# Two-layer graph network: x's second quarter in pieces, loads reordered, a projection and several splits moved

### What is the reference?

```python
# x: (2048, 256), adj: (2048, 2048), sparse, adj > 0 where there is an edge
head = (adj > 0) / max(sqrt(count of adj > 0 in the row), 1e-12)
inc  = adj + head
x    = layernorm(x + (inc @ x) / inc.sum(-1))
type_sum = adj @ x
attn_a, attn_b = sigmoid([type_sum, x] @ Wa.T + ba), sigmoid([type_sum, x] @ Wb.T + bb)
h = x @ W_sa
scores = (h @ a_left)[:, None] + (h @ a_right)[None, :]
e = where(adj != 0, exp(-leaky_relu(scores, 0.01)), 0)
x_a = (e / (e.sum(1) + 1e-5)) @ h
x_b = adj @ (x @ W_gcnb) + b_gcnb
out = layernorm(x + sigmoid(attn_a * x_a + attn_b * x_b))
```

### What does the change do?

The second quarter of x comes in two pieces, as the first did, each split by ScalarE on its own. The first quarter of block 0 is split by VectorE (`first_hi`), and for block 0's first two quarters the first matmuls run by halves, the ones on the sign first. Loads are issued in another order and behind other waits: the fourth quarter of x goes ahead of the second half of block 2. Block 0's projection stands behind block 2's second half product. The third and fourth groups' scores are stored at pairs 8 and 12 and spread at pairs 10 and 14. Pair 4 is split ahead of the loop, and the first aggregate ahead of pair 7's exponentials. In the tail the projections of blocks 12 and 13 stand each behind one product. There are 17 warming transposes in place of 20.

```diff
+            def load_x_pieces(q):
+                a, b, c = q * QT, q * QT + QT // 2, (q + 1) * QT
+                sp.dma_start(x1[:, a:b, :], x[:, a:b, :]).then_inc(x_first[q], 16)
+                sp.dma_start(x1[:, b:c, :], x[:, b:c, :]).then_inc(x_in[q], 16)
+
             load_piece(0)
-            sp.dma_start(x1[:, 0:QT // 2, :], x[:, 0:QT // 2, :]).then_inc(x0_in, 16)
-            sp.dma_start(x1[:, QT // 2:QT, :], x[:, QT // 2:QT, :]).then_inc(x_in[0], 16)
+            load_x_pieces(0)
             load_piece(1)
-            load_x(1)
-            sp.wait_ge(direct_in[0], 16)
+            load_x_pieces(1)
+            sp.wait_ge(x_in[0], 16)
             load_part(1, 0)
-            sp.wait_ge(x_in[0], 16)
+            sp.wait_ge(direct_in[1], 16)
             load_part(0, 1)
+            sp.wait_ge(x_first[1], 16)
             load_x(2)
             sp.wait_ge(x_in[1], 16)
...
             load_part(2, 0)
             sp.wait_ge(part_in[1][0], 16)
+            load_x(3)
+            sp.wait_ge(part_in[0][1], 16)
             load_part(2, 1)
-            sp.wait_ge(part_in[0][1], 16)
-            load_x(3)
             sp.wait_ge(x_in[2], 16)
...
                 load_pair(m)
-                if m == 3:
-                    store_left(2)
-                    spread_left(2)
-                if m == 5:
-                    store_left(3)
-                if m == 6:
-                    spread_left(3)
+
+                if m in (8, 12):
+                    store_left(m // 4)
+                if m in (10, 14):
+                    spread_left((m - 2) // 4)
...
-            direct_hi(0, 0, 1)
-            first_x_to_hi()
+            x_pieces_to_hi(0)
             direct_hi(0, 1, 1)
-            x_to_hi(1)
+            x_pieces_to_hi(1)
...
                 split_hi(b + 1, 0)
-                h_to_hi(b - 2)
+                if b > 2:
+                    h_to_hi(b - 2)
                 if b + 2 < NB:
                     positives(b + 2)
+                if b == 2:
+                    h_to_hi(0)
...
             x1_to_hi(L)
+            cols_hi(4)
             relus(2)
...
                     exp_hi(m + 2)
+                if m == 4:
+                    agg_to_hi(0)
                 if m + 3 < NP:
                     exps(m + 3)
...
+            def first_hi():
+                nc.vector.tensor_copy(hi_0[0][:, quarters(0, 1), :], as_tiles(0, quarters(0, 1))).then_inc(hi0_first, 1)
...
             h_rest(L)
+            cols_lo(4)
             exp_lo(1)
...
                     sigmoid_sum(g - 1)
+                if m == 4:
+                    agg_to_lo(0)
                 if m + 3 < NP:
                     mask(m + 3)
...
-            keep_busy(20)
+            keep_busy(17)
...
                 turn(b + 1, 0)
-                project_h(b - 2)
+                if b > 2:
+                    project_h(b - 2)
                 inc_product(b, 1)
+                if b == 2:
+                    project_h(0)
                 turn_x1(b - 1)
...
                 for m in range(NP - TAIL, NP):
-                    if r == 0 and m == NP - 2:
-                        project_g(NB - GB)
-                        project_g(NB - GB + 1)
                     if r == 0:
                         exp_ready(m)
                     for j in range(2):
                         last = exp_blocks(m, j, r)
+                        if r == 0 and m == NP - 2:
+                            project_g(NB - GB + j)
```

More of the change, by code:

```diff
@@ L151, in two_layer_gnn @@
         x_pad = sem("x_pad")
-        direct_in, x0_in, xhi0_first = [sem(f"direct_in{i}") for i in range(2)], sem("x0_in"), sem("xhi0_first")
+        direct_in, hi0_first = [sem(f"direct_in{i}") for i in range(2)], sem("hi0_first")
+        x_first, xhi_first = [sem(f"x_first{q}") for q in range(2)], [sem(f"xhi_first{q}") for q in range(2)]
         posacc_done, cnt0_done, cntg0_done = sem("posacc_done"), sem("cnt0_done"), sem("cntg0_done")
@@ L442, in direct_ready @@
             def direct_ready(b, q):
-                if b == 0 and q < 2:
+                if b == 0 and q == 1:
                     act.wait_ge(direct_in[q], 16)
@@ L450, in direct_hi, with x_pieces_to_hi @@
                 nc.scalar.copy(hi_0[b][:, quarters(q, n), :], as_tiles(b, quarters(q, n))).then_inc(hi0_done[b], n)
[L452 to L456, removed]
-            direct_hi(0, 0, 1)
-            first_x_to_hi()
+            def x_pieces_to_hi(q):
+                a, b, c = q * QT, q * QT + QT // 2, (q + 1) * QT
+                act.wait_ge(x_first[q], 16)
+                nc.scalar.copy(x_hi[:, a:b, 0:D], x1[:, a:b, :]).then_inc(xhi_first[q], 1)
+                act.wait_ge(x_in[q], 16)
+                nc.scalar.copy(x_hi[:, b:c, 0:D], x1[:, b:c, :]).then_inc(xhi_done, 1)
+            x_pieces_to_hi(0)
             direct_hi(0, 1, 1)
-            x_to_hi(1)
+            x_pieces_to_hi(1)
             direct_hi(1, 0, 2)
@@ L582, in _ @@
                 g, kp = m // PG, m % PG
-                if m + 4 < NP - 1:
+                if 4 < m + 4 < NP - 1:
                     cols_hi(m + 4)
@@ L596, in _ @@
                     left_factors()
-                if kp == 4:
+                if kp == 4 and g > 0:
                     agg_to_hi(g)
@@ L644, in x_to_lo @@
                 q = first // QT
-                if q == 0:
-                    dve.wait_ge(xhi0_first, 1)
+                if q < 2:
+                    dve.wait_ge(xhi_first[q], 1)
                 dve.wait_ge(xhi_done, q + 1)
@@ L696, in direct_lo @@
             def direct_lo(b, q, n):
-                dve.wait_ge(hi0_done[b], q + n)
+                if b == 0 and q == 0:
+                    dve.wait_ge(hi0_first, 1)
+                else:
+                    dve.wait_ge(hi0_done[b], q + n - (b == 0))
                 t = quarters(q, n)
@@ L724, in _ @@
             direct_pos(0, 0, 1)
+            first_hi()
             direct_lo(0, 0, 1)
@@ L964, in direct_products @@
             def direct_products(b, q):
[L967 to L971, removed]
+                all_four, halves = slice(q * QT, (q + 1) * QT), [slice(q * QT + i * QT // 2, q * QT + (i + 1) * QT // 2) for i in range(2)]
+                first = [(k, t) for t in halves for k in ("ph", "hh")] if b == 0 and q < 2 else [("ph", all_four), ("hh", all_four)]
+                for kind, tiles in first + [("lh", all_four), ("pl", all_four), ("hl", all_four)]:
+                    if kind == "ph":
+                        pe.wait_ge(pos0_done[b], q + 1)
+                        if tiles.stop - tiles.start < QT and tiles.start == q * QT:
+                            pe.wait_ge(xhi_first[q], 1)
                         else:
                             pe.wait_ge(xhi_done, q + 1)
-                    if kind == "ph":
-                        pe.wait_ge(pos0_done[b], q + 1)
+                    if kind == "hh":
+                        if b == 0 and q == 0:
+                            pe.wait_ge(hi0_first, 1)
+                        else:
+                            pe.wait_ge(hi0_done[b], q + 1 - (b == 0))
                     if kind == "lh":
@@ L979, in direct_products @@
                         pe.wait_ge(xlo_done[q], QT)
-                    for t in range(q * QT, (q + 1) * QT):
-                        if t == QT // 2 and kind == "hh":
-                            pe.wait_ge(xhi_done, 1)
+                    for t in range(tiles.start, tiles.stop):
                         left = hi_0[b][:, t, :]
```

### What did one profiled run look like?

The page is one execution under the profiler, slowest core; times in us unless marked ns, Lnnn a source line. Parts: engine busy times, 40 slices in busy tenths (PEclk is TensorE's granted clock), DMA queues, the critical chain, the costliest instruction groups (busy, mean ns, idle before and its releaser), DMA issues.

```text
span 351.8 us, 6502 instructions
## 1 busy us (share of the span) xinstructions
PE 337.8 (96%) x2460; PEld 319.8 (91%) x2460; DVE 274.2 (78%) x478; ACT 264.4 (75%) x364; POOL 58.8 (17%) x113
## 2 busy tenths in 40 slices
PE   8898999999999999998998999999999999999992
PEld 7898999999999999987987989899999899898892
DVE  3578988888888888786678658987669976688775
ACT  4668677888888873869889849988869998497630
POOL 1317133222322222220000001100003000020012
PEclk9999999999999999999999999999999999999999
DMA  7967333353375103344733311441302623111001
GB/s 237 360 226 238 122 121 122 120 150 130 133 115 197 60 1 126 115 91 75 156 106 115 119 60 61 160 143 60 119 2 92 208 76 105 61 62 60 2 15 45
DMA packets 13662, 40.14 MB, mean 114 GB/s; under 512 B 3392, under 2 KB 5568, under 8 KB 11968
## 3 DMA queue, kind: packets, MB, share of 16 engines
q1 hardware_dynamic: 13632, 39.74, 35.6%
HBM read 37.63 MB, written 2.11 MB: 113 GB/s over the span
## 4 chain that ended last, share of the span: by engine, by line
PE 70%; DVE 12%; DMA 10%; ACT 3%; issue 2%; POOL 1%; POOLq 0%; SPq 0%; ACTq 0%; DVEq 0%
PE e_acc L937 13%; PE e_acc L939 13%; PE e_acc L938 13%; PE agg L937 6%; PE agg L938 5%; PE agg L939 5%; DMA sl_scratch<-nodecols 3%; PE e_acc L933 3%; PE agg L933 3%; DMA rows<-adj_t 3%; DVE e_lo L781 2%; PE g_out L937 2%; PE g_out L939 2%; PE g_out L938 2%; DMA rows<-adj 2%
## 5 line engine op out<-in xcount | busy, mean ns | idle before, releaser
L939 PE MATMUL e_acc<-h_hi,e_lo 128*128 128x258 f32 x256 | 72.3, 282 | 0.0
L938 PE MATMUL e_acc<-h_lo,e_hi 128*128 128x258 f32 x256 | 72.3, 282 | 0.0
L937 PE MATMUL e_acc<-h_hi,e_hi 128*128 128x258 f32 x256 | 72.2, 282 | 0.0
L937 PE MATMUL e_acc<-x_hi,blk_hi 128*128 128x256 f32 x224 | 64.2, 286 | 0.0
L939 PE MATMUL e_acc<-x_hi,blk_lo 128*128 128x256 f32 x224 | 63.0, 281 | 0.0
L938 PE MATMUL e_acc<-x_lo,blk_hi 128*128 128x256 f32 x224 | 62.8, 280 | 0.0
L781 DVE TENSOR_TENSOR e_lo<-e,e_hi 128x1024 fp32r<-128x1024 f32 x32 | 39.1, 1223 | 20.5 <-ACT e_hi L525 20.4
L937 PE MATMUL agg<-ct_hi,x_hi 128*128 128x512 f32 x128 | 50.4, 394 | 2.4 <-DVE agg_lo L787 1.4
L939 PE MATMUL agg<-ct_hi,x_lo 128*128 128x512 f32 x128 | 50.1, 392 | 0.0
L938 PE MATMUL agg<-ct_lo,x_hi 128*128 128x512 f32 x128 | 50.1, 391 | 0.0
L938 PEld LDWEIGHTS e_acc<-h_lo,e_hi 128*128 128x128 f32 x256 | 48.4, 189 | 1.1
(11 more groups left out here) (125 smaller groups left out, 653.5 us busy)
## 6 DMA issues: line engine op xcount, KB each, us to landing
c<-adj_t SPq DMA_DIRECT2D x32, 512.0 KB, 3.3
rows<-adj SPq DMA_DIRECT2D x13, 1024.0 KB, 4.8
x<-x SPq DMA_DIRECT2D x3, 512.0 KB, 6.6
rows<-adj_t SPq DMA_DIRECT2D x3, 512.0 KB, 5.8
out<-z SPq DMA_DIRECT2D x3, 512.0 KB, 3.2
rows<-adj SPq DMA_DIRECT2D x2, 512.0 KB, 6.9
sl_rows<-sl_scratch SPq DMA_DIRECT2D x4, 256.0 KB, 5.7
w_f<-w_cat SPq DMA_DIRECT2D x1, 520.0 KB, 6.1
```

The lines of the kernel that those rows point to most:

```text
L937: nc.tensor.matmul(dst, hi, mv_hi, start=start, stop=False)
L938: nc.tensor.matmul(dst, hi, mv_lo, start=False, stop=False)
L939: return nc.tensor.matmul(dst, lo, mv_hi, start=False, stop=stop)
```

### What were the times without the change?

| | |
|---|---|
| median of 3 runs | 352.76 us (352.5 to 355.59) |
| profiled execution, its span | 353.63 us, 351.8 us |
| TensorE (PE) busy | 337.8 us (96%) |
| VectorE (DVE) busy | 274.2 us (78%) |
| ScalarE (ACT) busy | 264.4 us (75%) |
| GpSimd (POOL) busy | 58.8 us (17%) |
| DMA sl_scratch<-nodecols, in the chain that ended last | 3.3% of the span |
| DMA share, 8 to 24 us | 0.93 of the 16 engines, 333 GB/s |
| granted TensorE clock | 0.998 |

### Faster or slower?

The edit cost 0.56% of the run time.

The changed kernel took 354.73 us (median of 20 executions, 352.17 to 356.78); the kernel before took 352.44 us (median of 20, 351.37 to 355.59) on the same chip. The ratio is 1.0056, with a 95% interval of 1.0032 to 1.0080: slower by about 2 us. The 20 executions of the changed kernel fall into two groups, 8 from 352.17 to 353.68 us and 12 from 354.61 to 356.78 us, and the median lies in the upper one. The profiled execution took 354.79 us, its span is 353.0 us.

What follows compares the result with a forecast made beforehand. The prediction took TensorE, busy 337.8 of 351.8 us, to bound the kernel. Its terms, -0.5 + 1.0 + 1.4 - 0.3 = 1.6 us, led from 352.76 to about 351, likeliest 350.8 us, range 348.0 to 353.3.

Steps and rivals of the forecast that it cites:

- VectorE's chain from this landing sets the start: Start: from block 2's second half landing at 17.49 us, VectorE works almost without a gap to block 1's normed rows, 39.19 us.
- moving block 0's projection trades one wait for another, for 0.2 us: Start: without the projection's 1.53 us TensorE reaches block 1's transpose at 37.9 us, waits until 39.19; gain some 0.2 us.
- the 1.4 us "on the second quarter of x": Start: TensorE's wait of 1.4 us, read as being for x's second quarter, should mostly go.
- the second half of block 2 (the half block) comes 0.5 to 1 us later: Start: x's fourth quarter goes ahead on full queues, delaying that landing 0.5 to 1 us; net loss about 0.5 us.
- the aggregate stage gains 1.0 and 1.4 us: Second layer: pair 4's earlier split removes a 1.0 us wait; moved scores' store and earlier aggregate split remove 1.4 us.
- the tail loses 0.3 us: Tail: splitting the last projections hides some aggregate wait, but the 0.4 us wait for neighbours' part grows; loss 0.3 us.
- The strongest case on the other side: Start and aggregate stage: half block and VectorE's chain 2.5 us later, one of two later waits stays; 354 us.

### Why was the prediction wrong?

Forecast was 350.8 us, between 348.0 and 353.3; measured were 354.73 us, slower instead of slightly faster.

**The main cause is the order of the loads at the start.** With all loads put back in their old order and behind their old waits and everything else of the change kept, the kernel took 350.38 us, 0.56% less than the kernel before; with the new order it takes 0.56% more. The new order costs 1.1%, about 4 us, more than all the rest of the change gains. It makes the second half of block 2 land later, at 19.98 us in the changed kernel, 16.99 with the old order in the same code, and 17.49 in the kernel before.

**That VectorE's chain from this landing sets the start: right.** From the landing to TensorE's transpose of block 1 it took 21.98 us in the kernel before, and 21.74 to 21.76 us in four variants with the change's moves, for landings from 16.99 to 19.77 us. The transpose follows the landing one for one. The chain isn't VectorE's alone, though: of the 21.70 us from 17.49 to 39.19 us it is busy for 18.43, and for 3.0 us it waits for the scales that GpSimd makes from its counts.

**That moving block 0's projection trades one wait for another, for 0.2 us: right.** The wait of 1.5 us ahead of the projection went, and one of 1.2 to 1.4 us ahead of block 1's transpose came. What is left is 21.98 - 21.75 = 0.23 us. One reading beside it was wrong: the 1.4 us "on the second quarter of x" were 1.09 us on that quarter and 0.33 us on the fourth. Nothing in the sum hangs on it.

**That the second half of block 2 (the half block) comes 0.5 to 1 us later, since the fourth quarter of x goes ahead of it: the step that failed.** It came 2.49 us later. The prediction counted only that swap, and in the kernel before the swap alone moved the landing by 1.05 us (to 18.54) and made the kernel 0.38% slower. The loads of blocks 0 and 1 and of x's third quarter, which the change puts behind later events, don't appear in the prediction, so they stood at nothing; they matter as much. With the swap undone and these left, the half block landed at 18.50, with these put back too at 16.99 us. So in the changed kernel the swap makes 19.98 - 18.50 = 1.48 and the other waits 18.50 - 16.99 = 1.51 us of the delay; x's second quarter in two pieces brings the landing 0.50 us forward (16.99 against 17.49). Each of these figures is from one trace, and two traces of one load order differed by 0.25 us.

The traces show where most of the second part goes: the queues run low. With the swap undone and the later waits left, they move 229 GB/s from 7 to 10 us; with the old waits 380 GB/s (244 in the changed kernel, 339 in the kernel before). The 0.45 MB that are missing are worth 1.2 us at 374 GB/s, an estimate from these two traces. The wait that stands directly ahead of the half block's issue is not to blame: without it the issue was 1.07 us earlier and the landing 0.2 us, which is within the spread of two traces of one load order.

By the Trainium skill's page "DMA: Bandwidth & Descriptors", section "Queues, rings and completion order", each DMA engine takes the descriptors of a ring in their order, though completion is not first in, first out. The traces fit the first half: with a quarter of x put ahead and nothing else changed, the half block landed 1.05 us later.

**What the prediction left out: TensorE's clock.** The late half block keeps VectorE from the fourth quarter's low part, TensorE waits 2.54 us, and afterwards its granted clock is 0.50 (1.2 GHz) from 27 to 29 us. TensorE's own slow transposes are only the beginning: they hand block 2 to ScalarE late, ScalarE's count of block 3 starts at 30.07 instead of 26.38 us (3.69 later, for a landing 2.49 later), and with it GpSimd's scale and VectorE's next block. With the wait filled by 20 transposes whose results nobody reads, the clock stayed at 1.00, landing to transpose fell from 23.03 to 21.76 us, and the kernel took 353.54 us, 0.34% more than the kernel before in place of 0.56%. So of the 1.1% that the new order costs, about 0.9% (3.2 us) is left when the clock doesn't fall, and the fall adds about 0.2% (0.8 us) to the median; the two intervals overlap.

It doesn't fall every time. In the variant with the half block issued earlier the profiled execution waited 2.1 us at the same place and kept 1.00. Of the changed kernel's 20 executions, 11 have a mean granted clock of 0.987 to 0.992, and they take 354.61 to 356.78 us; the other nine have 0.994 to 0.997, and eight of them take 352.17 to 353.68 us (the ninth 355.45). With the wait filled, all ten have 0.994 or more, and none takes over 354.40 us. In the execution that was traced the fall costs about 1.3 us. The medians of those eight and of the other twelve, 352.79 and 355.32 us, lie further apart than that; what else differs between them isn't shown, as only one execution was traced.

**That the aggregate stage gains 1.0 and 1.4 us: the first right, the second over-counted.** Both waits are gone from the changed kernel's profile. But the 1.4 us was read from a single execution of 353.63 us, 1.2 us above the median. In another kernel with the same second layer the wait isn't there: SyncE waited 4.4 us for the scores' store in place of 6.4, and pair 7's load was issued 14.4 us after the last block's transpose in place of 16.5. So the mechanism was right, that the stall on the store holds back pair 7; the size was that of one execution. The moves of the second layer alone brought 0.40% (350.79 us), about 1.5 us, not the 2.4 us, 0.7%, that I added up.

**That the tail loses 0.3 us: right.** From the tail's first projection to the end it took 20.0 us before (331.80 to 351.8) and 20.4 after (332.58 to 353.0); the wait for the neighbours' part grew from 0.4 to 1.1 us, and the wait for the aggregate went (0.5 us).

From the forecast gain of 1.6 us to the measured loss of 2.3 us it is 3.9 us. An estimate of its parts, put together from different runs: the landing, 2.5 in place of 0.7 us later, 1.8; the clock 0.8; the aggregate stage 0.9; the tail 0.1. That makes 3.6 us; another 0.3 us are the median before, 352.44 in place of 352.76 us.

The strongest case on the other side, as I wrote it, was a landing 2.5 us later for 354 us. The landing came to the hundredth, but the case also wanted one of the aggregate stage's two waits to stay, and both went; the fallen clock, which it didn't have, stood in for it. That 354 us is close to 354.73 is in part luck. I had given the case almost no weight and let the range end below it.

### What carries over to other kernels?

Where one engine works almost without a gap from a landing to the first point at which another needs it, that landing prices the start: name the transfer, and follow every change of order and of issue ahead of it, also those that seem to concern other data. Moving loads "in order of need" should be judged by the longest chain behind each load, not by which comes first in the matmuls; here the half block has 21.8 us of work behind it, while the fourth quarter of x, when it comes last, costs TensorE a wait of 0.9 us, after which it still comes to block 1's transpose 1.4 us early. A wait put ahead of a load can let the queues run low and so delay loads that stand far behind it: look at the rate in the stretch that follows. And a wait read in one profile is an event, not yet a cost: check whether the profiled execution lies above the median before adding the wait to a sum.

### What did the runs show of the hardware?

A wait of TensorE can cost more than its length. Idle for 2.54 us, it went on at 2.4 GHz until 26 us, then at 1.2 GHz, and was back at 1.00 at 30 us; idle for 1.96 us in the second layer it fell to 0.50 as well, and after 2.1 us in another kernel's profile it stayed at 1.00. What decides between these can't be told from these traces.

VectorE and GpSimd seem to hold each other up. In the changed kernel's timeline a VectorE step with two inputs in SBUF starts together with a GpSimd subtraction:

```profile
38.14 1.02 DVE L737 SCALAR_TENSOR_TENSOR y<-y,rdeg,x 128x256 f32<-128x256 f32 x1
38.14 0.74 POOL L356 TENSOR_TENSOR x_lo<-x,x_hi 128x256 fp32r<-128x256 f32 x1 [1.14 <-ACT x_hi L430]
```

It takes 1.02 us; the same step takes 0.48 us in the kernel before, where the subtraction runs from 34.09 to 34.82 us:

```profile
34.90 0.48 DVE L721 SCALAR_TENSOR_TENSOR y<-y,rdeg,x 128x256 f32<-128x256 f32 x1
```

In the two traces in which the clock kept 1.00 with a landing as late as this, the subtraction is done before the step, too, and the step takes 0.48 us. So it seems to be the fall that brought the two together, which would make 0.54 us of the 1.3 us that it cost. VectorE isn't always the one that takes longer: block 0's step of the same kind begins at 30.05 us, between two GpSimd steps that split the weights; it takes 0.48 us, and the second GpSimd step takes 1.56 us where the first took 1.30. The Trainium skill's page "SBUF — State Buffer", section "SBUF: two separate sides", says that a VectorE step with two inputs in SBUF and a GpSimd step that reads SBUF share a pair of ports as an exclusive lock, and that the later one waits until the other is done. The trace fits: 0.54 us more, for a neighbour of 0.74 us; no run tested it by itself.

The store of 512 single scores, 2 KB in all, is slow, and so are loads near it. In the six traces with the store moved to pair 8 it lands 9.8 to 11.0 us after its issue, and the next pair's load, issued 4 us behind it, 9.0 to 10.4 us after its own; the median of these loads is 3.4 to 3.8 us on those profiles' pages. The load directly ahead of the store took 3.2 to 6.3 us in five of the six traces and 10.0 us in the sixth, the one in which TensorE waited 1.96 us for the aggregate. Whether the store's small pieces are what holds the loads up wasn't tried.
